# Edge MLP of a graph network: the 64-row first layer laid out as two halves on 128 partitions

## The diff under test

z1 of a group is now two halves of 256 edges, one in partitions 0 to 63 and one in 64 to 127 of a bank: each product names a column tile of the array. An fp32 product is recorded as two passes, each with its own weight load. The B tiles go to the halves in turn. h1 is 128 x 256. z2 of a group is two products of 256 columns on two row tiles, with W2 held twice in SBUF, into two banks (both z2 banks now serve one group); one activation reads both. Layer 3 and all behind it are as before, and so are the gathers.

```diff
-        bank = [ctx.enter_context(nc.psum_tensor(f"bank{i}", [P, 512], fp32)) for i in range(8)]
+        banks = ctx.enter_context(nc.psum_tensor("bank", [P, 8, 512], fp32))
+        bank = [banks[:, i, :] for i in range(8)]
...
-        w2 = sb("w2", [H1, H2])
+        w2 = sb("w2", [2 * H1, H2])
...
-                sp.dma_start(w2[:], W2).then_inc(w2_in, 16)
+                for f in range(2):
+                    sp.dma_start(w2[f * H1:(f + 1) * H1, :], W2).then_inc(w2_in, 16)
...
-                h1 = fsb("h1", [H1, 2, GE])
+                h1 = fsb("h1", [2 * H1, 2, GE // 2])
...
-                z1, z2, z3 = bank[0:2], bank[2:4], bank[4:6]
+                HE = GE // 2
+                z1 = [bank[b][:, 0:HE] for b in range(2)]
+                z2 = banks[:, 2:4, 0:HE]
+                z3 = bank[4:6]
...
-                            nc.tensor.matmul(z2[b][:, :], w2[:], h1[:, b, :], start=True, stop=True).then_inc(behind_dstready, 1)
+                            for f in range(2):
+                                rows = slice(f * H1, (f + 1) * H1)
+                                last = nc.tensor.matmul(z2[:, f, :], w2[rows, :], h1[rows, b, :], start=True, stop=True,
+                                                        tile_position=(f * H1, 0))
+                            last.then_inc(behind_dstready, 1)
...
-                            nc.tensor.matmul(z1[b][0:H1, :], A_w[:, u, :], OT[:, b, :], start=True, stop=False)
+                            for f in range(2):
+                                nc.tensor.matmul(z1[b][f * H1:(f + 1) * H1, :], A_w[:, u, :], OT[:, b, f * HE:(f + 1) * HE],
+                                                 start=True, stop=False, tile_position=(0, f * H1))
                             pe.wait_ge(b_in[u], (g - u) * (16 * T // U) + 16 * tiles(g))
-                            for j in range(T):
-                                last = nc.tensor.matmul(z1[b][0:H1, j * P:(j + 1) * P], B_g[:, u, j, :], ident[:],
-                                                        start=False, stop=(j == T - 1))
+                            for k in range(T):
+                                f, j = k % 2, k // 2
+                                last = nc.tensor.matmul(z1[b][f * H1:(f + 1) * H1, j * P:(j + 1) * P],
+                                                        B_g[:, u, f * 2 + j, :], ident[:],
+                                                        start=False, stop=(j == 1), tile_position=(0, f * H1))
...
-                            nc.scalar.activation(h2[:, b, :], z2[b][:, :], ACT.Relu, bias=b2c[:]).then_inc(h2_ready, 1)
+                            nc.scalar.activation(h2[:, b, :].rearrange("p (f e) -> p f e", f=2), z2, ACT.Relu, bias=b2c[:]).then_inc(h2_ready, 1)
...
-                            nc.scalar.activation(h1[:, b, :], z1[b][0:H1, :], ACT.Relu).then_inc(h1_ready, 1)
+                            nc.scalar.activation(h1[:, b, :], z1[b], ACT.Relu).then_inc(h1_ready, 1)
```

More of the change, by code:

```diff
@@ L294, in _ @@
                 sp.wait_ge(base_in, 16)
-                sp.wait_ge(w2_in, 16 * 5)
+                sp.wait_ge(w2_in, 16 * 6)
             @block.scalar
@@ L796, in _ @@
                         pe.wait_ge(r1, t + 1)
-                        nc.tensor.matmul(bank[1][:, 0:P], w2[:], g1[:], start=True, stop=True).then_inc(t2, 1)
+                        nc.tensor.matmul(bank[1][:, 0:P], w2[0:H1, :], g1[:], start=True, stop=True).then_inc(t2, 1)
                         pe.wait_ge(r2, t + 1)
```

## What the kernel has to compute

```python
h = relu(layernorm(x))
msg = concat([h[dst], h[src] - h[dst]], -1)       # 64
a = relu(msg @ W1 + b1)                           # 64
a = relu(a @ W2 + b2)                             # 128
a = relu(a @ W3 + b3)                             # 64
m = a @ W4 + b4                                   # 32
out = x + segment_sum(m, dst) / max(count, 1)
```

## Where the time went without the edit

| what | value |
|---|---|
| time, median of 3 | 4151.08 us (4148.73 to 4151.92) |
| profiled execution | 4148.98 us, span 4147.2 us |
| PE (TensorE products) busy | 4034.7 us, 97% |
| PEld (TensorE weight loads) busy | 2768.7 us, 67% |
| POOL (GpSimd) busy | 3079.1 us, 74% |
| ACT (ScalarE) busy | 1632.2 us, 39% |
| DVE (VectorE) busy | 1174.1 us, 28% |

### Profiler output for the unedited kernel

How to read it: one execution, slowest core, us unless ns; L and a number is a source line. 1 busy time by engine, 2 the same in 40 slices (tenths; PEclk the granted TensorE clock), 3 DMA queues, 4 the chain that set the end, 5 groups by cost and what they waited for, 6 DMA issues and landing times. The chain is left out here.

```text
span 4147.2 us, 91152 instructions
## 1 busy us (share of the span) xinstructions
PE 4034.7 (97%) x27708; PEld 2768.7 (67%) x27708; DVE 1174.1 (28%) x2541; ACT 1632.2 (39%) x4099; POOL 3079.1 (74%) x3251
## 2 busy tenths in 40 slices
PE   6899999999999999999999999999999999999998
PEld 4577777776666666666666666666666666666666
DVE  4222222222222222222222222222222222222222
ACT  3344444444333333333333333333333333333334
POOL 4777777777777777777777777777777777777774
PEclk7899999999999999999999999999999999999998
DMA  4211111111111111111111111111111111111111
GB/s 139 49 29 29 29 29 29 29 29 29 29 29 29 29 29 29 29 29 29 29 29 29 29 29 29 29 28 29 29 28 29 29 29 28 29 29 29 29 29 31
DMA packets 199388, 132.90 MB, mean 32 GB/s; under 512 B 143066, under 2 KB 145455, under 8 KB 198902
## 3 DMA queue, kind: packets, MB, share of 16 engines
q0 software_dynamic: 103136, 105.82, 13.5%
q1 hardware_dynamic: 96122, 26.65, 2.9%
q10 hardware_dynamic: 96, 0.02, 0.0%
HBM read 120.97 MB, written 9.60 MB: 31 GB/s over the span
## 5 line engine op out<-in xcount | busy, mean ns | idle before, releaser
L148 POOL DMA_INDIRECT B_g<-B_tab,idx x3223 | 3058.5, 949 | 1014.5 <-issue 978.4
L703 DVE CAST OT<-bank 96x512 bf16<-96x512 f32 x806 | 553.6, 687 | 2617.0 <-PE bank L648 2617.0
L640 PE MATMUL bank<-ident,B_g 128*64 128x128 f32 x6448 | 890.6, 282 | 39.3 <-DMA B_g<-B_tab,idx 16.8
L631 PE MATMUL bank<-h,w 64*128 64x512 f32 x1612 | 906.5, 642 | 0.0
L617 PE MATMUL bank<-w,h 128*128 128x64 f32 x6448 | 891.8, 281 | 0.0
L640 PEld LDWEIGHTS bank<-ident,B_g 128*64 128x64 f32 x6448 | 733.0, 140 | 202.9 <-DMA B_g<-B_tab,idx 175.9
L617 PEld LDWEIGHTS bank<-w,h 128*128 128x128 f32 x6448 | 781.1, 191 | 99.3 <-issue 6.3
L672 ACT ACTIVATE h<-bank,b2c 128x512 f32<-128x512 f32 x806 | 554.2, 688 | 695.3 <-PE bank L631 695.3
L662 ACT ACTIVATE h<-bank 128x256 f32<-128x256 f32 x806 | 309.6, 384 | 1082.6 <-PE bank L617 1080.9
L677 ACT ACTIVATE h<-bank 64x512 f32<-64x512 f32 x806 | 476.6, 591 | 619.2 <-PE bank L640 618.7
L648 PE MATMUL bank<-ident,O 128*96 128x128 f32 x3224 | 533.0, 289 | 24.5 <-DVE O L698 24.5
(11 more groups left out here) (75 smaller groups left out, 686.5 us busy)
## 6 DMA issues: line engine op xcount, KB each, us to landing
B_g<-B_tab,idx POOLq DMA_INDIRECT x3223
A_w<-A_tab SPq DMA_DIRECT2D x806, 12.0 KB
A_tab<-A_p SPq DMA_DIRECT2D x2, 1125.0 KB
big<-zeros SPq DMA_DIRECT2D x5, 322.3 KB
out_dram<-o_sb SPq DMA_DIRECT2D x10, 156.2 KB
big<-in_src SPq DMA_DIRECT2D x1, 1536.0 KB
big<-in_dst SPq DMA_DIRECT2D x1, 1536.0 KB
B_tab<-B_sb SPq DMA_DIRECT2D x2, 750.0 KB
```

Source lines behind the costliest of these rows:

```text
L148: nc.gpsimd.indirect_dma_start(out=B_g[:, u, j, :], out_offset=None, in_=B_tab[:, :], in_offset=bass.IndirectOffsetOnAxis(ap=idx[:, u, j:j ...
L631: nc.tensor.matmul(z2[b][:, :], w2[:], h1[:, b, :], start=True, stop=True).then_inc(behind_dstready, 1)
L640: last = nc.tensor.matmul(z1[b][0:H1, j * P:(j + 1) * P], B_g[:, u, j, :], ident[:], start=False, stop=(j == T - 1))
L703: nc.vector.tensor_copy(OT[:, b, :], ot_ps[0:KA, :]).then_inc(otc_ready, 1)
```

## Forecast, written ahead of the run

The prediction took GpSimd's issue of the gathers as the bound: 806 groups at 5.0 us are 4030 us, and the tables ahead and the division behind fill the rest. It forecast 4149 us, between 4143 and 4158 us.

## Timing with the edit

Run time stayed within half a per cent, up by 0.34%.

The changed kernel took 4168.76 us (4152.45 to 4176.65), the kernel before 4151.86 us (4148.36 to 4154.9), 14 runs each: ratio 1.0034, 95% interval [1.0024, 1.0045]. It is slower, and its times lie 24 us apart where they lay 7 us apart before. The profiled execution took 4174.91 us, near the upper end.

A forecast was written before the change was run, and what follows sets the result against it.

The forecast's parts named there:

- GpSimd's issue of the gathers paces the loop: In the loop, GpSimd issues each gather in 1.25 us, so a group of four costs 5.0 us; TensorE needs 4.71 us.
- 3.7 us before, which the prediction hoped to win: GpSimd's waits in the whole run for indices that the products release, named as left to win: 3.7 us.
- what was hoped for: If the column tiles overlap, about half of the B products' 1.1 us a group goes, and something like it from z2.
- the same slack: TensorE's waiting for gathers in the loop, about 0.3 us a group before and longer after, said to absorb a lower clock.
- a gather costs 1.25 us whatever TensorE does: GpSimd's gather issue in the loop: 1.25 us each, at the same rate early, 160 in 200 us, as later.
- tiles that take turns: Rival: no overlap, three bare weight loads a group, TensorE at 5.18 us, about 4295 us; slower by over 0.2% had chance 0.08.

The follow-up runs named there:

- run 15: Not a follow-up run: part of the sentence "gathers can run 15 groups ahead of the products", so no change and no measured time belong to it.

## Looking back

### Why the prediction was wrong

- The main cause: the change made TensorE so much faster that it caught up with the gathers, and from then on it ran at half its clock for about half of the loop, and at half when the gathers ended. At 2.4 GHz a group now takes 3.75 us (4.71 before) against 5.0 us for its four gathers. TensorE caught up, waited (0.50 and 1.35 us in two groups running, in one case), and was then at 1.2 GHz for mostly 75 to 102 us, at 6.68 us a group; 28 times in the loop. With two unread products put into each group, tiles and all else unchanged, the granted clock went from 0.73 back to 0.98 and the time from 4168.76 to 4145.44 us. The wait alone is not the cause of the low clock: the kernel before waited for gathers 470 times and its clock fell 32 times in the loop, for 10.2 us at most; the kernel with the unread products waited 657 times, 238.3 us in all (54 times and 53.8 us with the change), and its clock fell twice. The Trainium skill, in "TensorE: Matmul & The Clock Gate", section "HAM oscillation — how this bites in real kernels", describes a loop that waits some 3 to 5 us for DMA between short pieces of work and loses its clock each time. This case's trace agrees on the swing, but not on the length of the waits, which were of at most 1.6 us here.
- What was right: GpSimd's issue of the gathers paces the loop. It issued 798 in 1000 us after the change, 799 before, and in the changed kernel it waited 5.5 us in the whole run for TensorE by way of the indices (3.7 us before, which the prediction hoped to win). The tiles also gave what was hoped for: the eight passes of the B products took 0.66 us instead of 1.09 at the full clock, the products of z2 0.70 instead of 1.12.
- The step that failed: "A lower clock from the longer waits would be taken from the same slack." The prediction put the cost of a lower clock at nothing. Inside the loop that held, since gathers can run 15 groups ahead of the products. At the end there is no slack: the groups that TensorE still has open when the last gather is issued run alone. From the start of the last gather to the last block it took 15.0 us before and 31.2 us in the profiled run after, where the clock was at 1.2 GHz until shortly after the gathers ended. How much is open should depend on where in its swing the last gather falls. That is not shown run by run, but it fits the scatter: 24 us between runs of the changed program, 5 us with the unread products, 7 us before (12 us in a later, larger set of runs).
- The second assumption that failed: that a gather costs 1.25 us whatever TensorE does. A gather that starts 0.05 to 0.40 us into a VectorE comparison of two operands in SBUF is held: all 146 of them took over 960 ns, where the median is 944 ns. Before, few met one once TensorE had caught up (41 long gathers behind the first 1000 us); now the steps of TensorE and VectorE drift across the gathers the whole time (127). The gathers took 3067.2 us in sum instead of 3058.5. With one operand of the comparison in PSUM they took 3043.0 us, and the changed kernel 4145.14 us; the kernel before, edited the same way, went from 4151.08 to 4132.34 us. The Trainium skill, in "SBUF — State Buffer", section "Who interferes with whom", says that a VectorE instruction with two SBUF inputs contends with a GpSimd instruction that reads SBUF. The runs agree, with 18.7 us for the kernel before.
- The shares: in the two profiled runs, 26.0 us apart, 16.3 us are the backlog, 8.5 us the stretch of the gathers, 1.2 us the start. The profiled run of the changed kernel lies near the upper end of its times. By the medians, 16.9 us apart, 12.8 us are left once neither kernel has long gathers; with the unread products as well, 4.7 us are left (4137.07 against 4132.34 us).
- The rival that the prediction named, tiles that take turns and 4295 us, did not happen. Its chance of 0.08 for slower stood for that mechanism alone; the lower clock was seen and priced at nothing.
- Open: why the clock stays at 1.2 GHz for tens of microseconds while the records show TensorE busy without a gap, and why two unread products a group prevent it. The kernel without tiles that left out half of the B products and half of those of layer 3 stayed there for the whole loop and took 5708.21 us, though it never waited for a gather.

### What to carry to other kernels

Before an engine off the pace is made faster, ask what it does with the time: a TensorE that outruns a fixed supply can spend half of a loop at half its clock (0.73 in the mean here, 0.97 before), and what it then has open when the supply ends is added to the run. Read the granted clock beside the busy share, and sum a loop as supply plus the part behind the last delivery. And where GpSimd issues the transfers that pace a loop, look at the VectorE instructions that run as one is issued: one operand moved to PSUM was worth 18.7 us here, more than the tiles cost.

### What the runs showed of the hardware that was not expected

- Taking about a quarter of TensorE's work (8 of 34 passes a group) out of the kernel before made it 37.5% slower: the clock stayed at 0.50 and the loop ran at TensorE's pace, about 6.9 us a group, with the engine recorded as 100% busy.
- Adding work made the changed kernel faster: two products of 128 x 256 more in each of 806 groups, 23 us less, at a clock of 0.98 instead of 0.73, although TensorE waited for gathers 657 times instead of 54.
- Two row tiles of fp32 products overlap only in part: four passes of 256 columns took 0.70 us where two of 512 took 1.12 us, 63% and not 50% of it; on column tiles eight passes took 0.66 us instead of 1.09 us, 61%.
- A gather on GpSimd that meets a VectorE comparison of two SBUF operands took up to 1.37 us instead of 0.94; with one operand in PSUM the mean is 944 ns, and the comparison is no slower (554 ns against 561).
